# Expert stage: four result buffers, late token numbers, expert order kept by SyncE, spare rows for each filling tile

## The diff under test

The result buffers `y` become four instead of two, with four semaphores, so the table has six columns instead of four. The token numbers are copied out of the loaded tile in the step that gates that tile, no longer two tiles ahead; the gates are read straight from the loaded tile, which is therefore released only when gating is done. The four table reads and waits that keep the order between experts are made by SyncE, in `allow`, ahead of the load of the tile four further on; GpSimd waits for one counter, `may_add`. Each filling tile has 256 dummy rows of its own, so it waits for the last real tile only. The table takes 31 instead of 27 small steps on VectorE.

```diff
-COLUMNS = 4
+SPARES = TILES - B * S * 2 // TT
+DEEP = 4
+COLUMNS = 2 + DEEP
...
-        do(v.tensor_tensor(first_tile[:, E:E + 1], past[:, E - 1:E], P("part"), ALU.mult))
+        do(v.tensor_tensor(first_tile[:, E:E + 1], past[:, E - 1:E], ends[:, E - 1:E], ALU.mult))
...
-        y = [sb(f"d_y{p}", [128, TB, D]) for p in range(2)]
+        y = [sb(f"d_y{p}", [128, TB, D]) for p in range(DEEP)]
...
             def _(sp):
                 def load(q, t, k, first):
...
                         hold(sp, xT_done, t - 3, passed)
-                        hold(sp, ends_kept, 2 * (t - 3), passed)
+                        hold(sp, number_kept, t - 3, passed)
+                        hold(sp, y_done, TB * (t - 3), passed)
...
+                def allow(t):
+
+                    for p in range(DEEP):
+                        earlier = sp.value_load(table[0:1, bass.ds(COLUMNS * t + 2 + p, 1)], min_val=16,
+                                                max_val=16 * TB * TILES // DEEP + 16)
+                        hold(sp, added[p], earlier, passed)
+                    sp.sem_inc(may_add)
...
                     for k in range(4):
+                        allow(4 * q + k - 4)
                         load(q, 4 * q + k, k, False)
+                for k in range(4):
+                    allow(TILES - 4 + k)
...
                 def step(t, k):
+                    hold(pool, number_kept, t + 1, passed)
                     hold(pool, y_done, TB * t + TB, passed)
-
-                    for p in range(2):
-                        earlier = pool.value_load(table[0:1, bass.ds(COLUMNS * t + 2 + p, 1)], min_val=16,
-                                                  max_val=16 * TB * TILES // 2 + 16)
-                        hold(pool, added[p], earlier, passed)
+                    hold(pool, may_add, t + 1, passed)
                     for j in range(TB):
                         nc.gpsimd.indirect_dma_start(
                             out, bass.IndirectOffsetOnAxis(ap=numbers[k][:, j:j + 1].bitcast(U32), axis=0),
-                            y[k % 2][:, j, :], None, compute_op=ALU.add).then_inc(added[k % 2], 16)
+                            y[k][:, j, :], None, compute_op=ALU.add).then_inc(added[k], 16)
...
-                    if later(t, 2):
-                        dve.wait_ge(added[k % 2], 16 * TB * ((t - k) // 2 + k // 2) + 16 if type(t) is int else
-                                    16 * TB * (2 * loop[0] + k // 2) + 16)
+                    if later(t, DEEP):
+                        dve.wait_ge(added[k], 16 * TB * ((t - k) // DEEP if type(t) is int else loop[0]) + 16)
+                    nc.vector.tensor_copy(numbers[k][:], xt[k][:, :, D + 1].bitcast(I32)).then_inc(number_kept, 1)
                     for j in range(TB):
-                        nc.vector.tensor_scalar(y[k % 2][:, j, :], yb[:, j, :], gates[k][:, j:j + 1], None,
+                        nc.vector.tensor_scalar(y[k][:, j, :], yb[:, j, :], xt[k][:, j, D:D + 1], None,
                                                 ALU.mult).then_inc(y_done, 1)
```

More of the change, by code:

```diff
@@ L106, in build @@
         if "C" in phases:
-            rows = nc.dram_tensor("rows", (SPARE + TT, ROW), F32, kind="Internal").ap()
+            rows = nc.dram_tensor("rows", (SPARE + SPARES * TT, ROW), F32, kind="Internal").ap()
             table = sb("table", [1, COLUMNS * 128], I32)
@@ L964, in _ @@
                 over_groups(pe, step)
+STEPS = 31
 def tile_table(nc, stack, sem, P, padding, rows, fill, table):
@@ L986, in tile_table @@
     first_tile = sb("t_first_tile", [128, E + 1])
-    before = sb("t_before", [128, 2])
-    beforei = sb("t_beforei", [128, 2], I32)
+    before = sb("t_before", [128, DEEP])
+    beforei = sb("t_beforei", [128, DEEP], I32)
     spare = sb("t_spare", [128, 1])
@@ L1025, in work_out @@
         do(v.tensor_reduce(entry[:, 1:2], cand[:], AX_X, ALU.add))
-        do(v.tensor_scalar(spare[:], past[:, E - 1:E], float(SPARE), None, ALU.mult))
+        do(v.tensor_scalar(spare[:], ends[:, E - 1:E], P("part"), -float(TT), ALU.subtract, ALU.mult))
+        do(v.tensor_scalar(spare[:], spare[:], float(SPARE), None, ALU.add))
+        do(v.tensor_tensor(spare[:], spare[:], past[:, E - 1:E], ALU.mult))
         do(v.tensor_tensor(entry[:, 1:2], entry[:, 1:2], spare[:], ALU.add))
@@ L1030, in work_out @@
         do(v.tensor_tensor(first_tile[:, 0:E], begins[:], begun[:], ALU.mult))
-        do(v.tensor_tensor(first_tile[:, E:E + 1], past[:, E - 1:E], P("part"), ALU.mult))
-        do(v.tensor_reduce(before[:, 1:2], first_tile[:], AX_X, ALU.add))
-        do(v.tensor_scalar(before[:, 0:1], before[:, 1:2], 1.0, None, ALU.add))
+        do(v.tensor_tensor(first_tile[:, E:E + 1], past[:, E - 1:E], ends[:, E - 1:E], ALU.mult))
+        do(v.tensor_reduce(before[:, DEEP - 1:DEEP], first_tile[:], AX_X, ALU.add))
+        for p in range(DEEP - 1):
+            do(v.tensor_scalar(before[:, p:p + 1], before[:, DEEP - 1:DEEP], float(DEEP - 1 - p), None, ALU.add))
         do(v.tensor_copy(beforei[:], before[:]))
-        do(v.tensor_scalar(beforei[:], beforei[:], 1, 5, ALU.logical_shift_right, ALU.logical_shift_left))
-        do(v.tensor_scalar(entryi[:, 2:4], beforei[:], 16, None, ALU.add))
+        do(v.tensor_scalar(beforei[:], beforei[:], 2, 5, ALU.logical_shift_right, ALU.logical_shift_left))
+        do(v.tensor_scalar(entryi[:, 2:2 + DEEP], beforei[:], 16, None, ALU.add))
+        return n[0]
     def pad(eng, experts):
@@ L1043, in pad @@
             row = eng.value_load(filli[0:1, e:e + 1], min_val=e * REGION, max_val=e * REGION + B * S)
-            eng.dma_start(rows[bass.ds(row, TT)], padding).then_inc(padded, 16)
+            eng.dma_start(rows[bass.ds(row, TT)], padding[0:TT]).then_inc(padded, 16)
     def spread(sp):
-        sp.wait_ge(t_step, 27)
+        sp.wait_ge(t_step, STEPS)
         sp.dma_start(in_dram, entryi[:]).then_inc(table_out, 16)
@@ L1176, in _ @@
                 sp.dma_start(number[:], tokens).then_inc(consts_in, 16)
-                sp.dma_start(rows[SPARE:SPARE + TT], padding).then_inc(consts_in, 16)
+                sp.dma_start(rows[SPARE:SPARE + SPARES * TT], padding[TT:]).then_inc(consts_in, 16)
                 with sp.Fori(1, G // 2) as h:
@@ L1427, in _ @@
                 dve.wait_ge(fill_done, G + 1)
-                work_out(dve)
+                assert work_out(dve) == STEPS
             @block.scalar
@@ L1596, in experts @@
         xt = [sb(f"d_xt{p}", [128, TB, ROW]) for p in range(4)]
-        gates = [sb(f"d_gates{p}", [128, TB]) for p in range(4)]
         numbers = [sb(f"d_numbers{p}", [128, TB], I32) for p in range(4)]
@@ L1613, in experts @@
         down_done = sem("d_down_done")
-        ends_kept = sem("d_ends_kept")
+        number_kept = sem("d_number_kept")
         yb_done = sem("d_yb_done")
         y_done = sem("d_y_done")
-        added = [sem(f"d_added{p}") for p in range(2)]
+        may_add = sem("d_may_add")
+        added = [sem(f"d_added{p}") for p in range(DEEP)]
         def over_tiles(eng, step):
@@ L1635, in load @@
                 def load(q, t, k, first):
-                    row = sp.value_load(table[0:1, bass.ds(COLUMNS * t + 1, 1)], min_val=0, max_val=SPARE)
+                    row = sp.value_load(table[0:1, bass.ds(COLUMNS * t + 1, 1)], min_val=0,
+                                        max_val=SPARE + (SPARES - 1) * TT)
                     if not first:
@@ L1647, in _ @@
                     for k in range(4):
+                        allow(4 * q + k - 4)
                         load(q, 4 * q + k, k, False)
+                for k in range(4):
+                    allow(TILES - 4 + k)
             @block.gpsimd
             def _(pool):
-                for p in range(2):
-                    pool.dma_start(out[B * S + p * TT // 2:B * S + (p + 1) * TT // 2],
-                                   padding[p * TT // 2:(p + 1) * TT // 2, 0:D]).then_inc(added[p], 16)
+                for p in range(DEEP):
+                    at, end = p * TT // DEEP, (p + 1) * TT // DEEP
+                    pool.dma_start(out[B * S + at:B * S + end], padding[at:end, 0:D]).then_inc(added[p], 16)
                 def step(t, k):
+                    hold(pool, number_kept, t + 1, passed)
                     hold(pool, y_done, TB * t + TB, passed)
-                    for p in range(2):
-                        earlier = pool.value_load(table[0:1, bass.ds(COLUMNS * t + 2 + p, 1)], min_val=16,
-                                                  max_val=16 * TB * TILES // 2 + 16)
-                        hold(pool, added[p], earlier, passed)
+                    hold(pool, may_add, t + 1, passed)
                     for j in range(TB):
@@ L1665, in step @@
                             out, bass.IndirectOffsetOnAxis(ap=numbers[k][:, j:j + 1].bitcast(U32), axis=0),
-                            y[k % 2][:, j, :], None, compute_op=ALU.add).then_inc(added[k % 2], 16)
```

(14 more changed lines are left out.)

## What the kernel has to compute

```python
def reference(x, ctx, ...):                       # x: 64 x 128 tokens of 128 floats
    x = x + cross_attention_16_heads(layernorm(x), ctx)
    x = x + ffn(layernorm(x))
    x = x + cross_attention_1_head(layernorm(x), ctx)
    x = x + moe(layernorm(x))
    return x

def moe(x, w_up, w_down, b_up, b_down, w_router): # 8 experts, hidden width 512
    top_vals, top_idx = top_k(x @ w_router.T, 2)
    gate = softmax(top_vals)
    h = gelu(w_up[e] @ x + b_up[e])               # for each expert e
    down = w_down[e] @ h + b_down[e]
    return sum over the two chosen experts of gate * down
```

## Where the time went without the edit

| What | Before |
|---|---|
| Measured, three runs | 1148.21, 1151.56, 1147.73 us |
| Profiled execution: span from first to last instruction | 1148.5 us |
| TensorE busy | 978.1 us (85%) |
| VectorE busy | 741.9 us (65%) |
| GpSimd busy | 680.0 us (59%) |
| ScalarE busy | 571.9 us (50%) |
| Expert stage, first to last accumulating DMA instruction | 815.5 to 1142.2 us |
| Same stage, 850 to 1100 us: TensorE busy in each 50 us | 42.7 to 46.2 us |
| VectorE waiting for the adds to land, before `y` | 119.9 us in 64 waits |

### Its profile

The page is one execution under the profiler, slowest core; times in us unless marked ns, Lnnn a source line. Parts: engine busy times, 40 slices in busy tenths (PEclk is TensorE's granted clock), DMA queues, the critical chain, the costliest instruction groups (busy, mean ns, idle before and its releaser), DMA issues. The chain is left out here.

```text
span 1148.5 us, 24544 instructions
## 1 busy us (share of the span) xinstructions
PE 978.1 (85%) x6530; PEld 856.6 (75%) x6530; DVE 741.9 (65%) x2486; ACT 571.9 (50%) x1116; POOL 680.0 (59%) x587
## 2 busy tenths in 40 slices
PE   4999999999999995999788888950989989898890
PEld 3888899898989884999466566540879878788780
DVE  6898988888898985774577667653334444344330
ACT  2666666666666653555245445420545545454450
POOL 6555666555555634442227777775477777677664
PEclk8999999999999997999568778755989999899995
DMA  3111111111111004000112222223344444444432
GB/s 117 32 35 30 29 37 45 30 29 29 33 31 29 15 11 165 1 0 1 29 31 76 76 73 80 77 63 93 53 60 58 64 56 62 55 62 60 58 45 20
DMA packets 73303, 55.97 MB, mean 49 GB/s; under 512 B 8321, under 2 KB 67713, under 8 KB 73122
## 3 DMA queue, kind: packets, MB, share of 16 engines
q1 hardware_dynamic: 48242, 36.90, 11.7%
q0 software_dynamic: 24896, 18.11, 11.6%
q10 hardware_dynamic: 128, 0.53, 0.2%
HBM read 26.64 MB, written 23.48 MB: 44 GB/s over the span
## 5 line engine op out<-in xcount | busy, mean ns | idle before, releaser
L1664 POOL DMA_INDIRECT out<-d_y,d_numbers x144 | 232.8, 1617 | 110.2 <-issue 84.6
L1733 ACT ACTIVATE d_hT<-d_psU,d_w 128x256 f32<-128x256 f32 x288 | 130.8, 474 | 109.9 <-PE d_psU L1773 105.6
L1773 PE MATMUL d_psU<-d_xT,d_w 128*128 128x256 f32 x576 | 157.3, 397 | 31.8 <-DVE d_w L1684 29.2
L304 POOL TENSOR_TENSOR a_kbd<-a_kparts,par 128x616 fp32r<-128x616 f32 x128 | 158.4, 1272 | 30.5 <-DVE a_kparts L385 30.5
L681 PE MATMUL a_psO<-a_vx,a_probsT 128*128 128x128 f32 x1280 | 163.9, 275 | 0.0
L1782 PEld LDWEIGHTS d_psY<-d_w,d_hT 128*128 128x128 f32 x1152 | 154.1, 195 | 7.9
L1196 POOL DMA_INDIRECT rows<-c_drow,c_slot x128 | 124.3, 971 | 53.8 <-issue 40.8
L1782 PE MATMUL d_psY<-d_w,d_hT 128*128 128x128 f32 x1152 | 154.4, 278 | 0.0
L681 PEld LDWEIGHTS a_psO<-a_vx,a_probsT 128*128 128x128 f32 x1280 | 153.3, 192 | 0.0
L1773 PEld LDWEIGHTS d_psU<-d_xT,d_w 128*128 128x128 f32 x576 | 101.8, 197 | 46.8 <-issue 36.4
L548 ACT ACTIVATE a_probs<-a_shifted 128x616 f32<-128x616 f32 x128 | 91.9, 718 | 66.4 <-DVE a_shifted L406 66.3
(11 more groups left out here) (201 smaller groups left out, 1773.5 us busy)
## 6 DMA issues: line engine op xcount, KB each, us to landing
d_xt<-rows SPq DMA_DIRECT2D x72, 130.0 KB, 2.3
W<-weights SPq DMA_DIRECT2D x8, 578.0 KB, 6.9
X<-x_in SPq DMA_DIRECT2D x16, 256.0 KB, 2.6
a_qT<-a_qT SPq DMA_DIRECT2D x32, 128.0 KB, 2.2
out<-X SPq DMA_DIRECT2D x16, 256.0 KB
a_ctx<-ctxT SPq DMA_DIRECT2D x16, 154.0 KB, 2.7
a_kT<-a_kT SPq DMA_DIRECT2D x32, 77.0 KB, 2.0
c_ctx<-ctxT SPq DMA_DIRECT2D x16, 154.0 KB, 2.4
```

The costliest lines, as they stand in the source:

```text
L304: nc.gpsimd.tensor_tensor(kbd[p][:, b, a, :].rearrange("p (h k) -> p h k", h=HH), kparts[:, a, b, :].unsqueeze(1).to_broadcast([128, HH, K ...
L1664: nc.gpsimd.indirect_dma_start(out, bass.IndirectOffsetOnAxis(ap=numbers[k][:, j:j + 1].bitcast(U32), axis=0), y[k % 2][:, j, :], None, co ...
L1733: nc.scalar.activation(hT[k % 2][:, c, :], psU[c][:, 0:TT], ACT.Gelu, bias=w[k][:, 2 * FF + c:2 * FF + c + 1]).then_inc(gelu_done, 1)
L1773: mm(psU[c][:, 0:TT], w[(k + ahead) % 4][:, c * 128:(c + 1) * 128], xT[(k + ahead) % 2][:], start=True, stop=True).then_inc(up_done, 1)
```

## On the chip

Run time went up by 2.5%.

The changed kernel takes 1176.93 us (median of four runs, 1175.94 to 1177.92), the kernel before in the same comparison 1147.97 us. The ratio is 1.0253, with a 95% interval of 1.023 to 1.0276: 2.5% slower, or about 29 us. The profiled execution's span grew from 1148.5 to 1173.9 us; its mean granted TensorE clock was 0.913 after and 0.899 before, and TensorE was busy for 979.0 us against 978.1 us, so neither the clock nor the arithmetic accounts for it.

The account below looks back on a forecast made before the run. SyncE's queue was taken to bound the expert stage: 60 x 4.6 + 8 x 7.2 + 3 x 3.8 = 345 us against 325 before, 20 us longer. Forecast 1166 us, range 1138 to 1184.

Parts of the forecast that it names:

- The old bound: Expert stage before: gating waits for the landing two tiles earlier, 8.2 us per two tiles, 4.1 us each; four buffers remove this.
- The new bound: SyncE's queue within an expert: about 1.7 us a load plus 2.9 us for four added reads, 4.6 us a tile.
- Changes of expert: About eight tile intervals where the expert changes: near 7.2 us each, where before it was about 6.3 us.
- Filling tiles: Last five tiles of the stage: about 4 us each, before 6.5 us each because they shared dummy rows.
- The sum: All 71 tile intervals of the expert stage: 345 us against 325 before, 20 us longer.
- The strongest other side: SyncE reads faster or overlaps reads with waits; GpSimd bounds at 3.85 us a tile, about 1118 us; faster had chance 0.21.

## Afterwards

### Why the prediction was right

The main cause is SyncE's time for its own instructions. With the order between experts added to the loads it needs 4.80 us a tile, and it paces the stage: 4.78 us from tile to tile within an expert, where the two-buffer loop before allowed 4.18 us. Changing the number of table reads alone moves the time both ways: with one read of four registers in place of four reads the kernel took 1124.23 us, with four 1176.93 us, with five 1223.26 us.

- **The old bound.** Forecast: gating waits for the landing of the tile two before, 8.2 us for two tiles, and four buffers remove this. In the changed kernel VectorE's wait for landings went from 119.9 us to none. That alone does not show that the buffers did it: with the same four buffers, but the order kept by four reads in GpSimd's queue, VectorE waited 106.7 us for landings again. The loop is shown to be lifted by the kernel that fetches the four counts with one read: VectorE has no such wait there either, at 3.98 us a tile, below the 4.1 us of the loop.
- **The new bound.** Forecast: SyncE at about 1.7 us for a load and 2.9 us for four reads and waits, 4.6 us a tile. Measured: 2.9 us for the four reads and 1.8 us for a load in one stretch, and 4.80 us a tile over four loads with the turn of the loop, which makes one interval in four 0.65 us longer (5.36 against 4.71 us). The mechanism and the sizes held. The 2.9 us came out right from a read taken as 0.66 us, with address steps added; the reads followed each other at 0.72 us. The mean of 4.78 us from tile to tile is 0.18 us above the forecast. The load got a fourth wait; the 1.7 us, a mean over all loads of the kernel before, already held the loop's turn, and no run takes the rest apart.
- **Changes of expert.** Forecast: 7.2 us, about 0.9 us more than before. Measured: 6.87 us against 6.66 us, 0.2 us more. The kernel before was read too low there (6.3 us), the new one 0.3 us too high. Eight such intervals make this worth under 3 us of the new total.
- **Filling tiles.** Forecast: from 6.5 us each to about 4 us. Measured: four intervals in 15.97 us in place of 24.83, 4.0 us each in place of 6.2; the 6.5 us was read from the last tile alone. With spare rows alone (dummy rows of its own for each filling tile, added to the kernel before), these intervals fell by 9.1 us and the time by 11 us to 1137.27 us, which confirms the size.
- **The sum.** Forecast: 345 us for the 71 intervals of the stage against 325 us before, 20 us longer, and 1166 us in all, in a range of 1138 to 1184. Measured: 352.9 us against 324.9 us, 28 us longer, and 1176.93 us. The 8 us between are 59 x 4.78 - 60 x 4.6 = 6.0 us within the experts, 15.97 - 3 x 3.8 = 4.6 us at the filling tiles, where the sum counted three intervals of 3.8 us and there are four of 4.0 us, less 2.6 us at the changes of expert.
- **The strongest other side.** It was priced at about 1118 us, if SyncE read the table faster and GpSimd bounded. The change did not do that, but the kernel that fetches the four counts with one read did, and took 1124.23 us, 3.98 us from tile to tile. That GpSimd alone bounds it is not shown: in a stretch where GpSimd's adds followed at 3.88 us a tile, SyncE needed 3.95 us a tile, and TensorE was busy for 49.06 of 50 us. The forecast did not count TensorE as a limit; that the figure of 1118 us came so close is in part luck.

What the design was right about: with the four reads in GpSimd's queue instead, four buffers and all else kept, the kernel took 1148.0 us, because that queue then needed 4.16 us a tile. That is no different from the kernel before, and 10.7 us longer than the kernel before with the spare rows alone. So four single reads in GpSimd's queue leave no gain within the experts; whether one read of four registers there would do, no run shows. In SyncE's queue it was the number of reads, four for each tile in front of a load, that turned the gain into a loss. Of the 24 us by which the kernel with one read on SyncE beats the kernel before, the spare rows give about 11 us, and the rest of the design about 13 us (1137.27 against 1124.23 us).

The Trainium skill, "DMA: Bandwidth & Descriptors", section "Latency and other measured facts", gives a floor of about 600 ns for a `tensor_load` and says that the compiler unrolls by four to amortize it. This case's trace differs on the single read: its load instruction took 267 ns (median of 288). No run here shows the unrolling. What the runs show is one load of four registers: it took 302 and 867 ns by turns, about 590 ns on average, against 4 x 267 = 1068 ns for four loads, and with it the kernel gained 52.7 us.

### What to carry to other kernels

When waits or order-keeping are moved to an engine that looks idle, count the instructions of its queue for each unit of work; a queue that only issues DMAs shows no busy time and can still be the bound. Reads of a table into registers cost about 0.7 us each here with bounds check and wait, so fetch all values of one step with one read. Measure that one read as well: the load of four registers took 302 ns on every second tile and 867 ns on the others. When one limit is lifted, look for others close behind it: with one read for each tile SyncE needed 3.95 us a tile, GpSimd 3.88 us, and TensorE was busy for 49.06 of 50 us. Where several tiles share a dummy target, give each its own: the serial landings at the end cost 9 to 11 us here.

### What the runs showed of the hardware

These lines are SyncE's table reads by instruction (duration ns min/median/max), first of the kernel after, with four reads a tile:

```profile
L1658 SPq FUSED_REGOPS  x543: 46/152/159, 802.9 to 1160.5; - x181
L1658 SPq TENSOR_LOAD <-table x288: 260/267/374, 802.6 to 1160.3; - x144
```

and then of the run with one read of four registers:

```profile
L1657 SPq FUSED_REGOPS  x339: 60/147/158, 804.8 to 1107.4; - x170
...
L1657 SPq TENSOR_LOAD <-table x72: 301/588/959, 803.9 to 1106.2; - x72
...
L1657 SPq TENSOR_LOAD <-table x1: 867/867/867, 876.5 to 876.5; - x1
...
L1657 SPq TENSOR_LOAD <-table x1: 302/302/302, 880.8 to 880.8; - x1
```

A read into one register is 267 ns of load, and the register operations and gaps around it bring one read with its wait to 0.72 us. The load of four registers is not free, and its median of 588 ns hides two kinds. The last two lines are the loads of two tiles in a row: for tiles 0, 2, 4 and so on it took 865 to 959 ns, for the tiles between 301 to 312 ns, in all 72 of them; the mean is 590 ns, 0.32 us more than a load of one register. So SyncE saved 4.80 - 3.95 = 0.85 us a tile, and not the 1.2 us expected of that run, which took the one read at the price of a single load. The four counts of tile t begin 24 t + 8 bytes into the table, a multiple of 16 for the tiles with the short load only. That fits, but no run with another layout shows that it is the cause. If every load took 302 ns, SyncE would need about (867 - 302)/2 = 280 ns less a tile, by an estimate from these two lines. GpSimd's queue took about as long for a read and its wait (0.72 to 0.74 us) as SyncE's.
